# Expert layer with the hidden products turned, and a third stage with scores in 32x64 products and norms applied by ScalarE

## What was changed

In the second stage the hidden layer is computed already turned: a 128-column piece of W1 is the stationary operand and the turned rows move, so that the hidden units lie on partitions, and the bias and the relu are one instruction for each piece (two pieces on ACT, two on DVE). The transposes of the hidden layer go, and with them one lag of the pipeline. GpSimd, idle in this stage before, copies the slot's W1 from a place that a register picks to a fixed one. The bias b1 is laid out with hidden units on partitions.

In the third stage the scores of a tile are eight products of 32 rows (four heads) by 64 stationary columns with 256 moving columns, in place of two 128x128 products with 512 moving columns. GpSimd makes one 128x512 tile of queries in place of two. Four products whose result nobody reads stand between the scores and the transposes. ACT applies three of the four norms (scale and bias, for which DVE makes one more small tile, `shift`), and ACT reads the scores before it copies the transposes and not behind the copies of k and q. The maximum of the scores is one instruction in the gap of the norm and not two halves. Some products and copies with 64 columns or rows become one with 128. The PSUM tiles are laid out anew.

```diff
         xs = [new(f"xs{m}", [P, D]) for m in range(UNROLL)]
+        w1 = [new(f"w1_own{m}", [P, M0]) for m in range(UNROLL)]
         xs_t = [new(f"xs_t{m}", [P, P]) for m in range(2)]
-        h = [new(f"h{m}", [P, M0]) for m in range(2)]
         h_t = [new(f"h_t{m}", [P, CH, P]) for m in range(2)]
...
+            def hidden(t, half):
+
+                for c in range(2 * half, 2 * half + 2):
+                    mm = pe.matmul(ps[:, 2 + 2 * half + t.m % 2, c % 2 * P:(c % 2 + 1) * P],
+                                   w1[t.m][:, c * P:(c + 1) * P], xs_t[t.m % 2][:, :], start=True, stop=True)
+                return mm
+
             def step(j):
                 if t := j.tile(3):
+                    pe.wait_ge(w1_ready, t.n + 1)
+                    pe.wait_ge(xt_ready, t.n + 1)
+                    wait(pe, first_ready, t.n - 1)
+                    hidden(t, 0).then_inc(first_done, 1)
+                    wait(pe, second_ready, t.n - 1)
+                    hidden(t, 1).then_inc(second_done, 1)
+                if t := j.tile(4):
                     expert = ahead.pop("expert") if ahead else number(pe, expert_i, t, E0 - 1)
-                    pe.wait_ge(xt_ready, t.n + 1)
-                    wait(pe, h_ready, t.n - 1)
-                    pe.matmul(ps[:, 2 + t.m % 2, :], xs_t[t.m % 2][:, :],
-                              keep.w1[:, bass.ds(expert, 1), :].rearrange("p o n -> p (o n)"),
-                              start=True, stop=True).then_inc(h_done, 1)
-                if t := j.tile(5):
-                    expert = number(pe, expert_i, t, E0 - 1)
                 if t := j.tile(2):
                     pe.wait_ge(loaded[t.m], 16 * (t.q + 1))
                     wait(pe, xt_ready, t.n - 1)
                     pe.transpose(ps[:, t.m % 2, 0:P], xs[t.m][:, :], w("ident")).then_inc(xt_done, 1)
                 if t := j.tile(4):
-                    pe.wait_ge(h_ready, t.n + 1)
-                    wait(pe, ht_ready, t.n - 1)
-                    for c in range(CH):
-                        mm = pe.transpose(ps[:, 4 + t.m % 2, c * P:(c + 1) * P], h[t.m % 2][:, c * P:(c + 1) * P], w("ident"))
-                    mm.then_inc(ht_done, 1)
-                if j.m < UNROLL - 1 and (t := Turn(j.q, j.m + 1, SLOTS).tile(3)):
-                    ahead["expert"] = number(pe, expert_i, t, E0 - 1)
-                if t := j.tile(5):
-                    pe.wait_ge(ht_ready, t.n + 1)
+                    pe.wait_ge(first_ready, t.n + 1)
+                    pe.wait_ge(second_ready, t.n + 1)
                     wait(pe, y_ready, t.n - 1)
                     for c in range(CH):
                         mm = pe.matmul(ps[:, 6 + t.m % 2, 0:D], h_t[t.m % 2][:, c, :],
                                        keep.w2[:, bass.ds(expert, 1), c, :].rearrange("p o n -> p (o n)"),
                                        start=(c == 0), stop=(c == CH - 1))
                     mm.then_inc(y_done, 1)
-
-            run_turns(pe, step, 5, tiles=SLOTS, ahead=4)
+                if j.m < UNROLL - 1 and (t := Turn(j.q, j.m + 1, SLOTS).tile(4)):
+                    ahead["expert"] = number(pe, expert_i, t, E0 - 1)
...
+        @block.gpsimd
+        def _(pool):
+            pool.wait_ge(tables_ready, 1)
+            pool.wait_ge(keep.ffn_loaded, 80)
+
+            def step(j):
+
+                if t := j.tile(1):
+                    expert = number(pool, expert_i, t, E0 - 1)
+                    wait(pool, second_done, t.n - UNROLL + 1)
+                    pool.wait_ge(tables_ready, 1)
+                    pool.tensor_copy(w1[t.m][:, :],
+                                     keep.w1[:, bass.ds(expert, 1), :].rearrange("p o n -> p (o n)")).then_inc(w1_ready, 1)
+
...
+                if t := j.tile(3):
+                    expert = number(act, expert_i, t, E0 - 1)
+
+                    act.wait_ge(first_done, t.n + 1)
+                    wait(act, y_done, t.n - 1)
                 if t := j.tile(2):
                     act.wait_ge(xt_done, t.n + 1)
-                    wait(act, h_done, t.n - 1)
+                    wait(act, second_done, t.n - 1)
                     act.activation(xs_t[t.m % 2][:, :], ps[:, t.m % 2, 0:P], ACT.Copy).then_inc(xt_ready, 1)
-                if t := j.tile(4):
-                    act.wait_ge(ht_done, t.n + 1)
-                    wait(act, y_done, t.n - 1)
-                    act.activation(h_t[t.m % 2][:, :, :].rearrange("p c n -> p (c n)"), ps[:, 4 + t.m % 2, :],
-                                   ACT.Relu).then_inc(ht_ready, 1)
-
-            run_turns(act, step, 5, tiles=SLOTS, ahead=4)
+                if t := j.tile(3):
+                    for c in range(2):
+                        last = act.activation(h_t[t.m % 2][:, c, :], ps[:, 2 + t.m % 2, c * P:(c + 1) * P], ACT.Relu,
+                                              bias=keep.b1[:, bass.ds(expert, 1), c])
+                    last.then_inc(first_ready, 1)
...
-                    wait(dve, ht_done, t.n - 1)
-                    dve.tensor_tensor(h[t.m % 2][:, :], ps[:, 2 + t.m % 2, :],
-                                      keep.b1[:, bass.ds(expert, 1), :].rearrange("p o n -> p (o n)"), ALU.add).then_inc(h_ready, 1)
-                if t := j.tile(5):
+                    dve.wait_ge(second_done, t.n + 1)
+                    wait(dve, y_done, t.n - 1)
+                    for c in range(2, CH):
+                        last = dve.tensor_scalar(h_t[t.m % 2][:, c, :], ps[:, 4 + t.m % 2, (c - 2) * P:(c - 1) * P],
+                                                 keep.b1[:, bass.ds(expert, 1), c], 0.0, ALU.add, ALU.max)
+                    last.then_inc(second_ready, 1)
...
+GROUP = 4
+WARM = 4
+ROWS_OF = GROUP * HD
...
         k_ps, q_ps = (ps[:, 0, k * P:(k + 1) * P] for k in range(2))
-        xq_ps = ps[:, 6, 2 * P:3 * P]
-        xq_ps = xq_ps.rearrange("p (r n) -> p r n", r=2)
+        xq_ps, hid_ps = ps[:, 4, 2 * P:3 * P], ps[0:M1, 4, 3 * P:4 * P]
         v_ps, xk_ps, lg_ps = ps[:, 1, 0:D], ps[:, 1, D:2 * D], ps[:, 1, 2 * D:2 * D + E1]
         st_ps = z_ps = ps[:, 2, 0:P]
         ffn_ps, wo_ps = ps[:, 2, P:2 * P], ps[:, 2, 2 * P:3 * P]
-        xkt_ps, hid_ps = ps[:, 7, P:2 * P].rearrange("p (r n) -> p r n", r=2), ps[0:M1, 6, P:2 * P]
-        s_ps = ps[:, 4:6, :]
-        turned_ps = ps[:, 7, 2 * P:3 * P], ps[:, 3, 0:P], ps[:, 3, P:2 * P]
-        mix_ps = ps[:, 3, 2 * P:2 * P + S], ps[:, 7, 0:S]
+        xkt_ps = ps[:, 5, 2 * P:3 * P]
+        s_ps = ps[:, 4:8, 0:GROUP * S]
+        warm_ps = ps[:, 1, 2 * P + 16:3 * P]
+        turned_ps = ps[:, 1, 3 * P:4 * P], ps[:, 3, 0:P], ps[:, 3, P:2 * P]
+        mix_ps = ps[:, 3, 2 * P:2 * P + S], ps[:, 0, 3 * P:3 * P + S]
...
-                for r in range(2):
-                    if t := j.tile(7):
-                        if r == 1 and not j.tile(4):
-                            wait(pe, xkt_ready, before(j, 3))
-                        mix(t, r, range(0 if r else EARLY, HALF)).then_inc(mix_done, 1)
-                    if t := j.tile(4):
-                        pe.wait_ge(qexp_ready, 2 * t.n + r + 1)
-                        if r == 0:
-                            pe.wait_ge(xkt_ready, t.n + 1)
-                            wait(pe, s_read, t.n)
-                        mm = pe.matmul(s_ps[:, r, :], xk_t[:, r, :], q_heads[:, r, :, :].rearrange("p h n -> p (h n)"),
-                                       start=True, stop=True)
-                        if r == 1:
-                            mm.then_inc(s_done, 1)
-
-                wait(pe, turned_ready, turned_before(j))
                 if t := j.tile(7):
-                    pe.wait_ge(mix_ready, 2 * t.n + 2)
-                if not j.tile(4):
-                    wait(pe, xkt_ready, before(j, 3))
-                for k, (lag, ready, src) in enumerate(turned):
-                    if t := j.tile(lag):
-                        pe.wait_ge(ready, t.n + 1)
-                        pe.transpose(turned_ps[k], src[t.m % len(src)][:, :], w("ident")).then_inc(turned_done, 1)
-
-
+                    mix(t, 0, range(EARLY, HALF)).then_inc(mix_done, 1)
+                    mix(t, 1).then_inc(mix_done, 1)
+                if t := j.tile(4):
+                    pe.wait_ge(xkt_ready, t.n + 1)
+                    wait(pe, s_read, t.n)
+                    pe.wait_ge(qexp_ready, t.n + 1)
                 if isinstance(j.n, int):
                     wait(pe, xk_ready, before(j, 5))
                     wait(pe, v_ready, before(j, 2))
                 wait(pe, top_ready, before(j, 8))
                 if t := j.tile(5):
                     mm_rows = pe.matmul(xk_ps, ctx_t[t.m][:, :], w("x1_wk"), start=True, stop=True)
-
+                if t := j.tile(4):
+
+                    for b in range(PER):
+                        for r in range(XH // GROUP):
+                            rows, own = slice(r * ROWS_OF, (r + 1) * ROWS_OF), slice(b * S, (b + 1) * S)
```

(142 more changed lines are left out.)

53 lines of the change are left out of this document (26 added, 27 removed).

## The computation

```python
x = norm(x + L0_attn(x))             # causal relu attention, 8 heads
x = norm(x + L0_xattn(ctx, x, mask)) # cross attention, 16 heads of 8, masked
x = norm(x + L0_ffn(x))              # top-1 of 8 experts: relu(x @ W1[e] + b1[e]) @ W2[e] + b2[e], times its probability
x = norm(x + L1_attn(x))             # linear recurrence: out_t = state q_t; state = .99 state + .01 v_t k_t^T
x = norm(x + L1_xattn(ctx, x))       # cross attention, 16 heads of 8; softmax over the queries, v = k
x = norm(x + L1_ffn(x))              # relu(x @ Ws1)^2 @ Ws2, and routed experts where a rounded probability is 1
norm(z) = (z - mean(z)) / sqrt(var(z) + 1e-5)   # over the 128 features
```

## Where the time went without the edit

| | |
|---|---|
| time, median of three runs | 881.2 us |
| the profiled execution: its time, its span | 879.54 us, 877.7 us |
| busy over the span: PE, PEld, DVE, ACT, POOL | 780.7, 531.3, 646.2, 416.0, 362.9 us |
| 400 to 470 us (second stage): busy PE, DVE, ACT, POOL of 70 us; granted clock | 54.36, 28.48, 18.46, 0; 0.87 |
| 470 to 500 us (second stage): busy PE, DVE, ACT, POOL of 30 us; granted clock | 27.21, 10.37, 9.35, 0; 1.00 |
| 640 to 720 us (third stage): busy PE, DVE, ACT, POOL of 80 us; granted clock | 75.82, 75.65, 47.89, 52.30; 1.00 |
| 720 to 800 us (third stage): busy PE, DVE, ACT, POOL of 80 us; granted clock | 76.32, 75.75, 49.87, 49.99; 1.00 |

### Its profile

How to read it: one execution, slowest core, us unless ns; L and a number is a source line. 1 busy time by engine, 2 the same in 40 slices (tenths; PEclk the granted TensorE clock), 3 DMA queues, 4 the chain that set the end, 5 groups by cost and what they waited for, 6 DMA issues and landing times. The chain is left out here.

```text
span 877.7 us, 24514 instructions
## 1 busy us (share of the span) xinstructions
PE 780.7 (89%) x7789; PEld 531.3 (61%) x7790; DVE 646.2 (74%) x2210; ACT 416.0 (47%) x1072; POOL 362.9 (41%) x388
## 2 busy tenths in 40 slices
PE   6899999999999999862989985799999999999984
PEld 4566666666666666540766663466666666666663
DVE  2768888888888888864333334679999999999883
ACT  3355555555555555420332322555665665665641
POOL 1234444444444444420000003456656656656530
PEclk9999999999999999965999995879999999999975
DMA  5452111111110001002111111001111111111000
GB/s 185 132 210 70 31 32 32 32 30 30 30 30 27 25 26 30 13 19 62 54 45 48 45 43 33 22 23 32 35 44 30 33 42 30 33 42 31 27 21 16
DMA packets 53946, 38.92 MB, mean 44 GB/s; under 512 B 6784, under 2 KB 51840, under 8 KB 53120
## 3 DMA queue, kind: packets, MB, share of 16 engines
q1 hardware_dynamic: 50544, 26.08, 10.1%
q10 hardware_dynamic: 1296, 7.91, 2.6%
q0 software_dynamic: 2048, 4.20, 1.6%
HBM read 26.10 MB, written 12.06 MB: 43 GB/s over the span
## 5 line engine op out<-in xcount | busy, mean ns | idle before, releaser
L557 POOL TENSOR_TENSOR e<-e,row_max 128x1024 f32<-128x1024 f32 x32 | 60.8, 1901 | 176.6 <-DVE row_max L684 176.6
L1239 POOL TENSOR_TENSOR q_heads<-xq_t,head_scaled 128x512 f32<-128x512 f32 x64 | 66.8, 1065 | 86.5 <-ACT xq_t L1197 86.5
L1046 PEld LDWEIGHTS ps_c<-e_c,v_heads_c 64*64 64x64 f32 x2048 | 70.7, 142 | 29.9 <-issue 23.4
L1246 POOL DMA_INDIRECT y_in<-mid_y,idx x32 | 31.3, 979 | 135.2 <-DVE idx L1260 130.2
L1046 PE MATMUL ps_c<-e_c,v_heads_c 64*64 64x64 f32 x2048 | 83.8, 231 | 0.8 <-DVE v_heads_c L1292 0.8
L1068 PE MATMUL ps_c<-q_heads,xk_t 128*128 128x512 f32 x128 | 75.1, 674 | 2.2 <-POOL q_heads L1239 1.6
L503 ACT ACTIVATE g<-ps 128x512 f32<-128x512 f32 x64 | 38.2, 597 | 79.8 <-PE ps L376 79.7
L174 ACT ACTIVATE n_log<-n_var 128x2 f32<-128x2 f32 (+2 forms) x74 | 15.1, 204 | 112.6 <-DVE n_var L197 107.1
L550 POOL TENSOR_TENSOR k_heads<-k_t,weights 128x1024 f32<-128x1024 f32 x32 | 60.9, 1904 | 17.3 <-ACT k_t L508 16.5
L376 PE MATMUL ps<-x_t,wqk 128*128 128x128 f32 x512 | 65.1, 280 | 1.2 <-ACT wqk L487 0.7
L1243 POOL TENSOR_TENSOR e_c<-e_c,row_max_c 128x1024 f32<-128x1024 f32 x32 | 60.7, 1897 | 7.9 <-DVE row_max_c L1274 7.9
(11 more groups left out here) (211 smaller groups left out, 1944.2 us busy)
## 6 DMA issues: line engine op xcount, KB each, us to landing
w<-in_w ACTq DMA_DIRECT2D x2, 2048.0 KB, 8.4
mid_x<-x SPq DMA_DIRECT2D x64, 64.0 KB, 1.6
xs<-mid_sorted SPq DMA_DIRECT2D x40, 64.0 KB, 1.8
mid_y<-y SPq DMA_DIRECT2D x40, 64.0 KB, 1.6
x_t<-in_x_t SPq DMA_DIRECT2D x32, 64.0 KB, 1.8
ctx_t<-in_ctx_p SPq DMA_DIRECT2D x32, 64.0 KB, 2.1
x_nat<-in_x SPq DMA_DIRECT2D x32, 64.0 KB, 2.0
b<-in_b ACTq DMA_DIRECT2D x1, 2048.0 KB, 8.6
```

The costliest lines, as they stand in the source:

```text
L557: pool.tensor_tensor(e[t.m % 2][:, :, :], e[t.m % 2][:, :, :], spread(row_max[t.m % 2][:, :], 2, S), ALU.subtract).then_inc(sub_ready, 1)
L1046: mm = pe.matmul(mix_ps[b][half * S:(half + 1) * S, :], v_heads[rows, half, h * HALF * HD:(h + 1) * HALF * HD], e[t.m][rows, half * HALF + ...
L1239: pool.tensor_tensor(q_heads[:, r, :, :], spread(xq_t[:, r, :], 1, HALF), spread(head_scaled[:, :], 2, S), ALU.mult).then_inc(qexp_ready, 1)
```

## Forecast, written ahead of the run

TensorE was taken to bound the second stage, VectorE and the transposes' wait for the norms the third. 881 - 12 (slots) - 2 (lag) + 0 (third stage) = 867 us, 844 to 886 in 8 cases of 10.

## On the chip

The edit cost 9.2% of the run time.

The changed kernel takes 959.0 us (median of four runs, 958.15 to 964.25) against 880.2 us for the kernel before (four runs here, three in the table above): 1.092 times as long (95% interval 1.086 to 1.098). The profiled execution took 959.28 us, its span is 957.5 us; before it was 877.7 us.

What follows compares the result with a forecast made beforehand.

Steps and rivals of the forecast that it cites:

- The second stage, priced at 12 us for the slots and 2 for the saved lag: Second stage, paced by TensorE: 0.3 us saved per slot, 12 us over 40 slots, plus 2 us for the dropped turn.
- register loads and waits: Second stage: work the transposes had covered, expected to take part of their saving, leaving 0.3 us a slot.
- the 1.15 of the estimate: Second stage: turned W1 products priced at 1.15 us a slot, like the W2 products they match in shape, 0.13 more.
- I sum this to a turn within 0.5 us of 9.32.: Third stage: gains and losses balance, a turn likeliest stays at 9.32 us, 0 us over some 35 turns.
- VectorE has slack behind the scores.: Third stage: idle time of VectorE behind the scores, counted among the gains of a turn, without its own size.
- The strongest way to the slower side, 893 us: Third stage: longer maximum and earlier score read lie whole on the norm chain, 0.74 us a turn, 26 us; slower 0.20.
- The whole maximum, feared at 0.67 us: Third stage: two halves of 0.67 us become one instruction ahead of the refinement, delaying it by up to 0.67 us.

## Looking back

### Why the prediction was wrong

The forecast was 867 us, 844 to 886, most likely faster; it is 959.0 us. What made the kernel slower is the third stage, which costs 101 us, measured by putting the old third stage behind the new second one (858.0 us). There were two causes, and the first helps to bring on the second. One turn waits for the norms of the turn before it. On that chain VectorE's x3 sum (the expert's output times its probability, plus the row that entered the expert) stands blocked behind a GpSimd instruction, in turns at full clock for 2.03 us in place of 0.35; and in the gap that the longer chain leaves, TensorE's clock falls to half. With the sum moved to a place where GpSimd is idle, and twelve unread products in place of four, the kernel took 886.4 us: 72.6 of the 101 us. With only the sum moved it took 912.9 us, 46 us less, with only the twelve products 953.0 us.

- **The second stage, priced at 12 us for the slots and 2 for the saved lag.** Right in mechanism, too small: 21.4 us, by the run of this stage alone. The prediction set the four transposes (0.60 us a slot) against slower W1 products (0.13) and counted 0.3 us a slot, since part of the saving was expected to go to register loads and waits. Almost nothing of it did: from one slot to the next in a plain stretch the step went from 2.51 to 1.90 us, and over all slots by 0.58 us; the W1 products take 1.06 us and not the 1.15 of the estimate. The saved lag shows less than its 2 us: from the last W1 products to the third stage's first sim product there are 16.3 us, 17.1 before. GpSimd's copies of W1 (0.61 us each) cost little, as was said: TensorE and its weight load waited for them 2.9 us in all.
- **"I sum this to a turn within 0.5 us of 9.32."** This is the step that failed: the sum weighed the norms, the maximum and the read of the scores, and put at nothing both the x3 sum's wait behind GpSimd and the clock that TensorE loses in a longer gap. A turn takes 13.0 us in the steady part. By turns at full clock the loss of some 3.6 us splits in three: about 9.35 us before, 10.25 with the sum moved and the clock held, 11.6 with the clock held and the sum where the change has it (the turns of the twelve-product kernel at a clock of 1.00), 13.0 as changed. That is about 0.9 us of plain chain, 1.35 of blocking and 1.4 of clock. The last two are not independent: moving the sum alone also gave back part of the clock, and took 46 us off; twelve products alone took off 6.
- **"VectorE has slack behind the scores."** The prediction counted this idle time as a reserve. It is there and of no use: VectorE is busy 51 of 80 us and yet sets the pace at one point of the turns at full clock. The prediction counted the second query tile of GpSimd as a thing that goes, and did not ask what takes its place. Before, the x3 sum met the first of two query tiles and was through after 0.91 us. Now one query tile is followed at once by the subtraction of the maximum, and in a turn at full clock the sum met that, 0.02 us after its start (716.06 and 716.04 us): 2.03 us. Median over the stage: 0.91 us before, 1.50 after, 0.35 when moved. The Trainium skill's page "SBUF — State Buffer", section "Who interferes with whom", says that a VectorE instruction with two inputs in SBUF contends with a GpSimd instruction that reads SBUF, that the ports they share are an exclusive lock, and that the order of issue decides which of them blocks the other. The trace agrees: the sum reads two SBUF tiles, started second, and ended at 718.09 us, the subtraction at 717.94.
- **The clock was not in the forecast at all**, though the change itself carries four unread products. In a turn of the changed kernel that began at full clock, TensorE's granted clock went from 1.00 to half behind a gap of 2.35 us and some sparse work, and came back only about 15 us later, after a whole turn at half clock. Products in the gap were no remedy by themselves: with twelve of them in place of four, two gaps of 0.42 and 0.74 us were left in a turn at full clock, the clock was 0.80 to 0.84 from 560 to 800 us, and at half clock the products held up the transposes by some 4 us. The Trainium skill's page "TensorE: Matmul & The Clock Gate", section "HAM oscillation — how this bites in real kernels", describes a loop in which TensorE waits in every round for a DMA and falls back to half clock each time. The trace agrees in kind, with 1.00 and 0.51 in neighbouring stretches of 10 and 15 us, though here TensorE waits for ScalarE and the clock is not lost in every turn.
- **The strongest way to the slower side, 893 us** from the longer maximum and the early read of the scores, was close to what is left without the two causes (886.4 us), but that is in part luck: 886.4 is the 858.0 of the second stage alone and 28 us more, where the forecast had 867 and 26, and the 28 us have partly other reasons. By the timelines of the kernel before and of the one with the sum moved and twelve products, both at full clock, ScalarE needs 3.76 us from the logarithm to the first copy of a transpose, against 2.02 before: it applies three norms (1.27 us) and reads the scores (1.00 us) ahead of that copy. About 1.0 us of these 1.7 is gained back in the rest of the turn. The whole maximum, feared at 0.67 us, would gain nothing alone if it were shorter: ScalarE's exponential, which stands ahead of the norms, ends at 677.72 us, about when VectorE's small link behind the maximum (`shift`, 677.54, 0.16 us) does. That split is read from the traces. A run that moved the read behind the copies of k and q took 11.1 us a turn in place of 10.25, since it also made TensorE wait for the read before the products that share the PSUM banks of the scores; so no run prices the read alone, and the last 0.9 us a turn is argued, not shown.

### What to carry to other kernels

Taking work off the busiest engine shortens a loop only if the chain of waits that closes the loop gets shorter too; follow that chain through the change, with every engine in its new order. When an instruction on one engine goes or is merged, look what then runs beside the small instructions of the other engine that shares memory access with it, and place those where that engine is idle: here moving two instructions was worth 46 us. And where a longer chain leaves TensorE idle in each turn, count with turns at half clock. Unread products took 26.5 us off here once the chain's own wait was shorter, and only 6 us before that; at half clock they are themselves work that the turn waits for.

### What was not expected of the hardware

The eight score products of 32 rows by 64 columns took 0.69 us at full clock, against 1.13 us for each of the two 128x128 products they replace. They are 16 instructions of 256 columns in place of 4 of 512, twice the columns in less than a third of the time; one after the other at the rate of the old ones they would have needed 4.5 us, which fits products that run beside each other on different parts of the array. From the kernel with the sum moved and twelve unread products:

```profile
675.64 0.69 PE L1103 MATMUL ps_c<-q_heads,xk_t 32*64 32x256 f32 x16
```

One of the two old products, from the kernel before:

```profile
650.02 1.13 PE L1068 MATMUL ps_c<-q_heads,xk_t 128*128 128x512 f32 x2
```

Half clock hides behind full busy shares: in the kernel after, TensorE shows 14.22 of 15 us busy in the stretch at a clock of 0.51.
